# First batch's last products kept in list order and fetched by list position; second batch's sums moved to places 2 to 18

## What was changed

The first batch's results are no longer scattered. ScalarE issues a plain store of each result tile, in list order, three tiles behind; GpSimd then fetches, for each tile of tokens, the three rows by their list positions (24 gathers, at its places 37 to 44). The scatter stays for the second batch. The second batch's sums run at tiles 2, 5, 7, 9, 11, 13, 16 and 18, and their gathers are issued in GpSimd's loop three places later, as before.

```diff
-    p2_rows = [nc.dram_tensor(f"p2_d{b}", (N * TOP + TB * P, D), ...) for b in range(B)]
+    listed_rows = nc.dram_tensor("listed_d", (TB * P, D), F32, kind="Internal").ap()
+    listed_d = listed_rows.rearrange("(i p) d -> i p d", p=P)
+    p2_rows = nc.dram_tensor("p2_d", (N * TOP + TB * P, D), F32, kind="Internal").ap()
...
-                    if r == 1:
+                    if r == 1 and b == 1:
...
+                    LISTED_AT = TB + 10
                     SUMS_AT, RESULTS_AT = (31, 33, 36, 38, 41, 43, 46, 48), TB + 11
+                    LATER_SUMS_AT = (2, 5, 7, 9, 11, 13, 16, 18)
 
                     def sum_at(u):
-                        return SUMS_AT[u] if u < NT else NT + 2 * (u % NT)
+                        return SUMS_AT[u] if u < NT else LATER_SUMS_AT[u - NT]
...
+                            def results(i):
+                                if i == 0:
+                                    results_stored(pool, 0)
+                                wait(pool, o_ready, i - LASTS + 1)
+                                for k in range(TOP):
+                                    fetch(pool, lasts[:, i % LASTS, k, :], listed_rows, listed[:, k, i:i + 1],
+                                          lasts_ld[i % LASTS])
...
                                 for u in range(NT):
-                                    if n == sum_at(u) + 3:
+                                    if n == sum_at(u) + 2:
...
                                 hidden(n)
-                                if n >= SEATS + 2:
+                                if n - SEATS - 2 >= TB:
                                     scatter(n - SEATS - 2)
+                                if 0 <= n - LISTED_AT < NT:
+                                    results(n - LISTED_AT)
...
-                                                add_tokens(pe, i, 1 if j == 0 else 2, psF, at_used)
+                                                add_tokens(pe, i, 2 if j == 2 else 1, psF, at_used)
...
+                            def list_results(n):
+                                act.wait_ge(yo_ready, n + 1)
+                                act.dma_start(listed_d[S_ORDER[n][1]], y_out[:, n % OUTS, :]).then_inc(yo_listed[n % OUTS], 16)
+
                             for n in range(LT):
                                 if n + 1 < LT:
                                     hidden_T(n + 1)
+                                if 0 <= n - 3 < TB:
+                                    list_results(n - 3)
...
-                                if j:
+                                if j == 2:
                                     dve.tensor_tensor(at_tile[:, i % AR, :, 1, :], ...)
...
-                            results_stored(sp, 0)
-                            for i in range(NT):
-                                wait(sp, o_ready, i - LASTS + 1)
-                                sp.dma_start(lasts[:, i % LASTS], p2_d[0][i]).then_inc(lasts_ld[i % LASTS], 16)
```

More of the change, by code:

```diff
@@ L140, in build @@
     h_d = [a.rearrange("(i p) h -> i p h", p=P) for a in h_rows]
-    p2_rows = [nc.dram_tensor(f"p2_d{b}", (N * TOP + TB * P, D), F32, kind="Internal").ap() for b in range(B)]
-    p2_d = [a[0:N * TOP, :].rearrange("(i p k) d -> i p k d", k=TOP, p=P) for a in p2_rows]
+    listed_rows = nc.dram_tensor("listed_d", (TB * P, D), F32, kind="Internal").ap()
+    listed_d = listed_rows.rearrange("(i p) d -> i p d", p=P)
+    p2_rows = nc.dram_tensor("p2_d", (N * TOP + TB * P, D), F32, kind="Internal").ap()
+    p2_d = p2_rows[0:N * TOP, :].rearrange("(i p k) d -> i p k d", k=TOP, p=P)
     out_tiles = out.rearrange("b (t p) d -> (b t) p d", p=P)
@@ L1585, in top3_mixture @@
                 toks = sb(st, "f_toks", [P, 2, LT], U32)
-                dest = sb(st, "f_dest", [P, LT], U32)
+                dest = sb(st, "f_dest", [P, TB], U32)
+                listed = sb(st, "f_listed", [P, TOP, NT], U32)
                 owner = sb(st, "f_owner", [1, 2, B, PLAIN + PARTS], I32)
@@ L1809, in found_tokens @@
                         one.step(dve.tensor_copy(pairi[:, :], pair[:, :]))
-                        one.step(dve.tensor_copy(dest[:, at], pairi[:, :]))
+                        one.step(dve.tensor_copy(dest[:, :], pairi[:, :]))
                 mixed = []
@@ L2086, in top3_mixture @@
                     hg_ld = [sem(f"f_hg_ld{i}") for i in range(SEATS)]
-                    w2_landed = [sem(f"f_w2_landed{e}") for e in range(E1)]
+                    w2_landed = [sem(f"f_w2_landed{i}") for i in range(RING)]
                     hT_mm = sem("f_hT_mm")
@@ L2091, in top3_mixture @@
                     yo_ready = sem("f_yo_ready")
+                    yo_listed = [sem(f"f_yo_listed{i}") for i in range(OUTS)]
                     yo_stored = [sem(f"f_yo_stored{i}") for i in range(OUTS)]
@@ L2103, in top3_mixture, with out_of @@
                     EXP_AT, DWT_AT, BIAS_AT, DIAG_AT = 14, 37, 2, S_MIXED + 2
+                    LISTED_AT = TB + 10
                     SUMS_AT, RESULTS_AT = (31, 33, 36, 38, 41, 43, 46, 48), TB + 11
+                    LATER_SUMS_AT = (2, 5, 7, 9, 11, 13, 16, 18)
                     def sum_at(u):
-                        return SUMS_AT[u] if u < NT else NT + 2 * (u % NT)
+                        return SUMS_AT[u] if u < NT else LATER_SUMS_AT[u - NT]
                     def landed(n, slot, ring):
                         return 16 * len([i for i in range(n) if i % ring == slot])
+                    def out_of(n):
+                        s = n % OUTS
+                        return (yo_listed[s], landed(n + 1, s, OUTS)) if n < TB else \
+                            (yo_stored[s], landed(n + 1, s, OUTS) - landed(TB, s, OUTS))
                     def results_stored(eng, b):
-                        for s in range(OUTS):
-                            eng.wait_ge(yo_stored[s], landed((b + 1) * TB, s, OUTS))
+                        for n in range((b + 1) * TB - OUTS, (b + 1) * TB):
+                            eng.wait_ge(*out_of(n))
                     def load_results(eng, tiles):
@@ L2119, in load_results @@
                         for i in tiles:
-                            eng.dma_start(last[:, i - NT], p2_d[1][i - NT]).then_inc(last_ld[i - NT], 16)
+                            eng.dma_start(last[:, i - NT], p2_d[i - NT]).then_inc(last_ld[i - NT], 16)
                     def fetch(pool, place, source, index, done):
@@ L2241, in hidden @@
                                 fetch(pool, hg[:, n % SEATS, :], h_rows[b], toks[:, 1, b * TB + i:b * TB + i + 1], hg_ld[n % SEATS])
+                            def results(i):
[5 more added lines that the diff above has]
+                                          lasts_ld[i % LASTS])
                             def scatter(n):
-                                b, i = S_ORDER[n]
+                                i = S_ORDER[n][1]
                                 pool.wait_ge(yo_ready, n + 1)
-                                pool.indirect_dma_start(p2_rows[b],
-                                                        bass.IndirectOffsetOnAxis(ap=dest[:, b * TB + i:b * TB + i + 1], axis=0),
+                                pool.indirect_dma_start(p2_rows, bass.IndirectOffsetOnAxis(ap=dest[:, i:i + 1], axis=0),
                                                         y_out[:, n % OUTS, :], None).then_inc(yo_stored[n % OUTS], 16)
@@ L2621, in _ @@
                                     lists(dve, one, psN, 1, 0)
+                                    one.step(dve.tensor_copy(listed[:, :, :], pki[:, :, :]))
                                 if n == 15:
@@ L2653, in evicted @@
                                         dve.wait_ge(po_stored[s], landed(LT, s, 2))
-                                wait(dve, yo_stored[n % OUTS], 16 * (n // OUTS))
+                                if n >= OUTS:
+                                    dve.wait_ge(*out_of(n - OUTS))
                                 dve.tensor_copy(y_out[:, n % OUTS, :], psT[:, n % 2, 0:D]).then_inc(yo_ready, 1)
@@ L2689, in _ @@
                                     for k in range(TOP):
-                                        weighted(i, k, lasts[:, i % LASTS, k, :], lasts_ld[i % LASTS], i // LASTS + 1)
+                                        weighted(i, k, lasts[:, i % LASTS, k, :], lasts_ld[i % LASTS], TOP * (i // LASTS + 1))
                             sums.end()
@@ L2710, in load_w2 @@
                             def load_w2(e):
-                                sp.dma_start(W2[:, e], t["f_W2T"][e]).then_inc(w2_landed[e], 16)
+                                sp.dma_start(W2[:, e], t["f_W2T"][e]).then_inc(w2_landed[e % RING], 16)
                             def store_sum(u):
@@ L2732, in _ @@
                                     load_w2(e)
-                                sp.wait_ge(w2_landed[e - 2], 16)
+                                sp.wait_ge(w2_landed[(e - 2) % RING], 16 * ((e - 2) // RING + 1))
                                 sp.sem_inc(w2_ld, 1)
```

## The computation

```python
def _route_dense(z, k, tau):                       # k = 3 of 12 experts
    topi = jax.lax.top_k(z, k)[1]
    topv = jnp.take_along_axis(z, topi, axis=1)
    w = jax.nn.softmax(topv / (tau + EPS), axis=1)
    ...
def _apply_mixture(x, dw, W):
    for e in range(W.shape[0]):
        y = y + x @ W[e].T * dw[:, e:e + 1]
...
h = _apply_mixture(x_flat, dw1, W1)                # W1: 12 x 1024 x 256
h = jax.nn.gelu(h, approximate=False)
y = _apply_mixture(h, dw2, W2)                     # W2: 12 x 256 x 1024
y = y + dw3 @ b2
...
x = x + _L1_ffn_ref(_layernorm(x, axis=-1), ...)
```

## Baseline

| | before |
|---|---|
| median of 3 runs | 1086.72 us (1084.93 to 1088.73) |
| the profiled execution's own time | 1087.69 us |
| its span in the profile | 1085.8 us |
| PE, PEld, DVE busy | 1026.9, 746.8, 634.9 us |
| ACT, POOL busy | 412.7, 284.1 us |
| mean granted TensorE clock | 0.986 |
| second product, first matmul to last copy out of PSUM | 816 to 1068 us of the span |

### One profiled run, no edit

One profiled execution on the slowest core, in us unless ns is written; L12 is line 12 of the kernel. 1 busy time (PEld: TensorE's weight loads), 2 busy tenths in 40 slices (PEclk: granted clock), 3 DMA queues, 4 the chain that ended last, 5 costly groups with the idle time before them and its releaser, 6 DMA issues. The chain is left out here.

```text
span 1085.8 us, 19815 instructions
## 1 busy us (share of the span) xinstructions
PE 1026.9 (95%) x6540; PEld 746.8 (69%) x6540; DVE 634.9 (58%) x1436; ACT 412.7 (38%) x808; POOL 284.1 (26%) x313
## 2 busy tenths in 40 slices
PE   7999989999899999999988999998989999899996
PEld 3788854588899888688865444433447777577784
DVE  3998857777444544565777888665411366634613
ACT  0566644433111222366664355544442222122230
POOL 1211110000011100201103222255433677554431
PEclk8999999999999999999999999999999999999998
DMA  8000050000499200470001444489999999774734
GB/s 233 2 1 0 1 171 22 0 2 1 133 339 347 78 1 0 164 315 1 11 30 56 168 163 170 171 308 340 355 352 420 363 322 343 239 253 146 219 121 170
DMA packets 72174, 177.25 MB, mean 163 GB/s; under 512 B 10717, under 2 KB 31183, under 8 KB 70556
## 3 DMA queue, kind: packets, MB, share of 16 engines
q1 hardware_dynamic: 47474, 102.09, 25.9%
q0 software_dynamic: 20896, 69.75, 19.3%
q10 hardware_dynamic: 3722, 4.33, 1.2%
HBM read 126.06 MB, written 47.97 MB: 160 GB/s over the span
## 5 line engine op out<-in xcount | busy, mean ns | idle before, releaser
L2411 ACT ACTIVATE shared<-f_psH 128x512 f32<-128x512 f32 x108 | 62.5, 596 | 111.4 <-PE f_psH L2312 80.5
L2312 PE MATMUL f_psH<-W,ctxT 128*128 (+2 forms) x216 | 99.3, 603 | 5.6 <-DVE f_stage L2507 2.4
L2361 PE MATMUL f_psT<-W,sel 128*64 (+2 forms) x432 | 100.2, 386 | 1.8 <-ACT sel L2436 1.4
L2312 PE MATMUL f_psH<-W,f_xTk 128*128 (+2 forms) x216 | 97.7, 595 | 2.7 <-ACT shared L2411 1.8
L2361 PE MATMUL f_psT<-W,f_xg 128*128 (+1 forms) x432 | 97.8, 380 | 1.9 <-DVE shared L2655 1.9
L2655 DVE COPY shared<-f_psT 128x256 f32<-128x256 f32 x54 | 22.6, 421 | 125.6 <-PE f_psT L2361 125.3
L2361 PEld LDWEIGHTS f_psT<-W,f_xg 128*128 128x128 f32 (+1 forms) x432 | 79.2, 188 | 12.8 <-issue 2.4
L2123 POOL DMA_INDIRECT f_xg<-xn_d,f_toks x54 | 55.9, 1036 | 113.6 <-PE f_psT L2288 104.7
L2361 PEld LDWEIGHTS f_psT<-W,sel 128*64 128x64 f32 (+2 forms) x432 | 64.1, 153 | 27.5 <-issue 5.2
L2123 POOL DMA_INDIRECT f_temps<-h_d,f_toks x54 | 52.9, 979 | 95.6 <-PE f_psH L2340 72.2
L1571 POOL DMA_DIRECT2D m_eos<-m_eo x32 | 16.8, 525 | 200.8 <-DVE m_eo L1468 199.6
(11 more groups left out here) (359 smaller groups left out, 2220.6 us busy)
## 6 DMA issues: line engine op xcount, KB each, us to landing
p_d<-shared SPq DMA_DIRECT2D x54, 512.0 KB, 3.1
W<-in_f_W1T SPq DMA_DIRECT2D x12, 1024.0 KB, 16.6
W<-in_f_W2T SPq DMA_DIRECT2D x12, 1024.0 KB, 10.8
m_wg<-in_m_Wg SPq DMA_DIRECT2D x16, 512.0 KB, 4.5
m_wu<-in_m_Wu SPq DMA_DIRECT2D x16, 512.0 KB, 5.8
m_wd<-in_m_Wd SPq DMA_DIRECT2D x16, 512.0 KB, 6.3
h_d<-a_W SPq DMA_DIRECT2D x16, 512.0 KB, 5.9
f_g<-p_d SPq DMA_DIRECT2D x8, 384.0 KB, 5.5
```

The lines of the kernel that those rows point to most:

```text
L2312: mm = pe.matmul(psH[at, n % 2, c, :], xTk[n % 2][:, k, at], weights, start=k == 0, stop=k == KD - 1)
L2361: mm = pe.matmul(psT[at, n % 2, 0:D], hT[n % 2][:, k, at], weights, start=k == 0, stop=k == KH - 1)
L2411: act.activation(po[:, n % 2, c * HH:(c + 1) * HH], psH[:, n % 2, c, :], ACT.Copy).then_inc(po_ready, 1)
```

## A guess before measuring

TensorE was taken to bound the kernel where the change acts. The terms -4.9 + 9 + 1 - 0.5 = +4.6 us gave about 1091 us, with a range of 1080 to 1100 us.

## Measured

Run time went up by 1.2%.

The kernel became slower: 1100.91 us (median of 10, 1097.83 to 1106.44) against 1087.39 us (median of 10). The ratio is 1.0122, 95% interval [1.0097, 1.0147]. The profiled execution took 1110.85 us with a span of 1109.0 us; it is 10 us longer than the median. Its second product also starts 4.8 us later than in the profiled execution of the kernel before: the first copies of a result out of PSUM are

What follows compares the result with a forecast made beforehand.

Steps and rivals of the forecast that it cites:

- the one wait that the forecast rested on: VectorE stands at the third sum, tile 7, until about 868 us for a buffer; TensorE waits 9 us.
- The gap of 4.9 us between 920 and 960 us goes: TensorE's idle time before the second batch's first hidden gather vanishes, as the last sum's store lands some 17 us sooner: -4.9 us.
- The gathers' bytes put off the end of W2's loading by 8 us: About 3.3 MB more pass on full DMA engines while W2 loads, moving its end from 856 to about 863 us.
- loads that hold their share: Strongest other side: W2 lands by about 854 us, only the gap goes, 1082 us; chance of over 0.3% faster 0.29.
- VectorE waits for the buffer of the first sum at tile 7, which costs 7 to 11 us: The first sum's store waits behind W2's loads; the third sum reuses its buffer, delaying tile 8's bias work; 9 us taken.
- my 9: TensorE's predicted wait for VectorE's bias work of tile 8, taken as 9 us from some 7 to 11.
- GpSimd falls behind at places 37 to 44, 1 us: Five issues a tile take 6.4 us against TensorE's 4.5; 15 of 17.5 us lead go, landing needs about 4: 1 us lost.
- The 0.5 us that smaller list products were to give back: Smaller list products were to save 0.5 us.

## Looking back

### Why the prediction was wrong

The forecast was 1091 us, 4.6 us slower, in a range of 1080 to 1100 us. The measured loss is 13.5 us (1100.91 against 1087.39 us). The direction was right, but not for the reason given: the one wait that the forecast rested on didn't come, and others came in its place.

**The main cause.** The second batch's sums were moved to the beginning of the second product, where W2 is still being loaded. The moved places alone, on the kernel before, gave 1099.61 us; the list stores alone gave 1087.45 us, no change. With the sums early and W2's loads cut to an eighth the kernel took 1088.46 us, and the same cut with the sums late took 1088.24 us. So some 12 us arise only where both meet. With full loads a gather for a sum lands 17.3 us (median) after its issue, with the cut loads 6.6 us. VectorE works in order and waits inside the sum, and the bias work that TensorE needs stands behind it.

**The gap of 4.9 us between 920 and 960 us goes: right.** The changed kernel is busy for 40.0 of those 40 us.

**The gathers' bytes put off the end of W2's loading by 8 us: this step failed.** I let the early gathers delay W2's loads and took the gathers themselves as landing in time. It was the other way round. Counted from the first copy of a result, the last load of W2 landed after 37.3 us, against 34.5 us before, and after 34.8 us with the moved places alone. (Counted from the start of the span it landed 7.6 us later, at 863.7 us, but the whole second product started 4.8 us later in that execution.) The loads kept their pace and the gathers paid: those of the first two sums took 8.2 us at first and 24.1 us at last. I had named loads that hold their share as the way to a faster kernel; they did, and the kernel was slower for it.

**VectorE waits for the buffer of the first sum at tile 7, which costs 7 to 11 us: this step failed too.** I put the late rows at nothing, without a reason, and let the wait come from the store. The changed kernel shows no wait there: the third sum starts at 875.82 us, 0.34 us behind the start of the copy before it, and the store had landed at 870.4 us. TensorE had already stood before, 6.0 us at the bias products of tile 3 and 4.2 us at those of tile 6, both because rows for the sums at tiles 2 and 5 came late. That these 10.2 us are near my 9 is chance. Without them the third sum might have met the store; no run shows that.

The pages before had half of the hint: in a stretch of 422 GB/s and a DMA share of 1.02 the engines were full. Full engines alone didn't make a gather late, as the hidden gathers of the kernel before landed after 8.8 us in that stretch; three more gathers for each sum did. The DMA engines served about as many packets of GpSimd's queue as of SyncE's from 819 to 852 us (1131 against 1353), but with 4.14 against 9.37 MB, so GpSimd's packets are the smaller ones, 3.7 against 6.9 KB in the mean. The Trainium skill ("DMA: Bandwidth & Descriptors", "Queues, rings and completion order") says that each engine goes round between the queues a whole packet at a time; the packet counts roughly agree with it. GpSimd issued 5.8 MB of gathers in those 33 us, more than its queue moved; that the gathers formed a line is my reading of it.

**The clock was left out.** Behind the two waits the granted clock was 0.66 over 7 us and 0.63 over 9 us, so part of each stretch ran at 1.2 instead of 2.4 GHz; 7 x 0.34 + 9 x 0.37 = 5.7 us of full-speed time went that way in that execution. TensorE had been idle for 6.0 and 4.2 us just before. The Trainium skill ("TensorE: Matmul & The Clock Gate", Part 1) describes a clock gate that sets the array's clock by how busy it has been, between a slow state and one of twice the speed; the trace agrees, with 1.97 us for eight turning products there against 1.10 us elsewhere.

**GpSimd falls behind at places 37 to 44, 1 us: right in kind, too small.** The changed kernel waits 2.9 us for hidden gathers there, and the list stores alone lose 2.95 us between 960 and 1060 us. The three hidden gathers that TensorE waited for in the kernel with the list stores alone landed after 6.0, 5.4 and 4.3 us, where I had taken 4.

**The staging copies of the four-part tile were not thought of.** With the sums at 8, 10, 11, 13, 15, 16, 18 and 20 the kernel took 1092.15 us against 1087.45 us with the sums at 8 to 22; TensorE waited 6.8 us at a tile of four parts, behind a sum whose rows came late. The changed kernel waited 3.3 us at that tile. With W2's loads cut, the same places as in the changed kernel left 1.7 us there and no loss in the median, so it isn't the early end by itself that costs. The missing gap brought no kernel below the time before.

In the profiled execution these parts add up: 10.2 us at the bias products, 5.7 us of clock behind them, 3.3 us at the four-part tile, 1.8 us of clock behind that (0.95 and 0.96 over 20 us each), 2.9 us for hidden gathers, less the gap of 4.9 us, make 19.0 us, and the second product took 18.5 us more. The 0.5 us that smaller list products were to give back no run separates.

What stays open: how the 12 us split between waiting and clock in an execution of median length, since the profiled one was 10 us longer; and what late gathers would cost if neither VectorE nor GpSimd stood in line, since putting VectorE's sums two tiles later mostly moved the wait to GpSimd (1106.82 us).

### What to carry to other kernels

Before work is moved earlier, look at the DMA share of the stretch where its inputs will be fetched. At a full share the new transfers may not delay the stream that fills it, but stand in line themselves: a gather that took 7 us took 17 us here. An engine that works in order hands that wait to whatever stands behind it. When two traces are compared, count from the start of the stage and not from the start of the span: 4.8 of the 7.6 us by which W2's last load landed later were a later start. Look for what stands behind the moved work in the queues of both the engine that fetches and the engine that consumes; a wait taken from one comes back on the other when a small ring of buffers ties them. A gap of a few microseconds that one late store causes is cheap beside two waits that also cost the clock.

### What was not expected of the hardware

- Six 512 KB gathers (128 rows of 4 KB) from GpSimd's queue landed after 8.2 to 24.1 us, median 17.3 us, while SyncE's 1 MB loads filled the DMA engines; those loads themselves went from 10.8 us (median over the kernel before) to only 11.5 us.
- Two idle stretches of 6.0 and 4.2 us were each followed by a stretch of low clock that lost 2.4 and 3.3 us more, a little over half of what the idling cost.
